# A recommendation tower on eight cores: 512-column sums, waits inside instructions, evenly spaced gathers, and the looked-up groups ahead of the gathered ones

**Trace summary.** One profiled execution on the slowest core, in us unless ns is written; L12 is line 12 of the kernel. 1 busy time (PEld: TensorE's weight loads), 2 busy tenths in 40 slices (PEclk: granted clock), 3 DMA queues, 4 the chain that ended last, 5 costly groups with the idle time before them and its releaser, 6 DMA issues.

```text
span 131.9 us, 3162 instructions; the slowest of 8 cores (117.9 to 131.9 us)
## 1 busy us (share of the span) xinstructions
PE 114.1 (87%) x1272; PEld 68.2 (52%) x1272; DVE 83.9 (64%) x82; ACT 47.7 (36%) x67; POOL 55.4 (42%) x84
## 2 busy tenths in 40 slices
PE   5929867697669976985989999999999999999993
PEld 4815333462335634634465565564555555558880
DVE  0069999682506798909458698888889888700110
ACT  4067497299950024939930420220200010020202
POOL 0889999888854490773828770000000000000000
PEclk9999999999955999999999999999999999999999
DMA  1799999999999961000000000000000000000000
GB/s 27 157 326 263 366 223 233 304 344 219 270 315 304 352 248 32 10 15 0 13 12 5 10 15 5 5 0 0 0 5 0 0 5 0 5 0 0 0 0 0
DMA packets 3919, 13.47 MB, mean 102 GB/s; under 512 B 1073, under 2 KB 1842, under 8 KB 3522
## 3 DMA queue, kind: packets, MB, share of 16 engines
q1 hardware_dynamic: 2624, 12.62, 32.1%
q0 software_dynamic: 1280, 0.66, 3.1%
q10 hardware_dynamic: 2, 0.00, 0.0%
HBM read 13.27 MB, written 0.00 MB: 101 GB/s over the span
## 4 chain that ended last, share of the span: by engine, by line
PE 68%; ACT 13%; issue 9%; DMA 6%; another core or an unknown queue 2%; SPq 1%; ACTq 0%
PE t_ps L610 21%; PE z_bank L651 18%; ACT one_hots L742 7%; PE turn_bank L673 6%; PE turn_bank L587 6%; DMA table<-hot_tables 6%; PE t_ps L587 5%; ACT one_hots L745 4%; PE z_bank L673 3%; PE t_ps L673 3%; PE t_ps L690 2%; PE turn_bank L600 2%; ACT emb L724 1%; PE t_ps L696 1%
## 5 line engine op out<-in xcount | busy, mean ns | idle before, releaser
L810 DVE TENSOR_TENSOR prod<-t_ps,emb 128x1024 f32<-128x1024 f32 x50 | 58.9, 1220 | 23.2 <-PE t_ps L610 14.0
L550 POOL DMA_INDIRECT gathered<-tbl,first x40 | 42.3, 1057 | 23.4 <-DVE prod L810 13.7
L610 PE MATMUL t_ps<-emb,w_sb 32*128 32x256 f32 (+1 forms) x400 | 34.4, 403 | 7.4 <-issue 4.0
L610 PEld LDWEIGHTS t_ps<-emb,w_sb 32*128 32x128 f32 (+1 forms) x400 | 22.5, 188 | 18.0 <-issue 17.0
L651 PE MATMUL z_bank<-prod,consts_sb 128*32 128x256 f32 x400 | 29.8, 394 | 0.2
L796 DVE TENSOR_SCALAR one_hots<-hot_idx,first 128x1024 f32<-128x1024 int32 x29 | 24.0, 896 | 7.3 <-DMA hot_idx<-hot_ids 6.2
L651 PEld LDWEIGHTS z_bank<-prod,consts_sb 128*32 128x32 f32 x400 | 13.1, 111 | 11.9 <-issue 6.7
L748 ACT COPY z<-z_bank 128x256 f32<-128x256 f32 x7 | 2.6, 372 | 45.2 <-PE z_bank L651 45.2
L742 ACT ACTIVATE one_hots<-hot_idx,first 128x1024 f32<-128x1024 int32 x15 | 17.1, 1139 | 4.7 <-DMA hot_idx<-hot_ids 4.7
L745 ACT ACTIVATE one_hots<-one_hots,first 128x1024 f32<-128x1024 f32 x15 | 17.2, 1149 | 1.4
L587 PE MATMUL t_ps<-one_hots,table 128*32 128x256 f32 x192 | 12.2, 382 | 5.3 <-DMA table<-hot_tables 2.9
(11 more groups left out here) (31 smaller groups left out, 41.2 us busy)
## 6 DMA issues: line engine op xcount, KB each, us to landing
hot_idx<-hot_ids SPq DMA_DIRECT2D x5, 512.0 KB, 6.1
w_sb<-w SPq DMA_DIRECT2D x1, 1792.0 KB
w_sb<-weights SPq DMA_DIRECT2D x1, 1664.0 KB
table<-hot_tables SPq DMA_DIRECT2D x3, 512.0 KB
w_sb<-weights SPq DMA_DIRECT2D x1, 1536.0 KB
table<-hot_tables SPq DMA_DIRECT2D x2, 640.0 KB
w_sb<-weights SPq DMA_DIRECT2D x1, 896.0 KB
gathered<-tbl,first POOLq DMA_INDIRECT x40
```

The lines of the kernel that those rows point to most:

```text
L550: nc.gpsimd.indirect_dma_start(gathered[:, i, t, DIM * q:DIM * (q + 1)], None, tables[ORDER[k]], bass.IndirectOffsetOnAxis(ap=idx[:, t, k: ...
L610: return nc.tensor.matmul(t_ps[:, s % T_RING, j, :], w_sb[rows, col:col + P], emb[rows, f // PER, :], start=True, stop=True)
L810: done = nc.vector.tensor_tensor(result, first, second.broadcast_to([P, 2, 2, ROWS]), ALU.mult)
```

**Timings so far.**

| | us |
|---|---|
| median of three runs | 134.11 (134.03 to 135.75) |
| the profiled execution: its own time | 133.43 |
| its span on the slowest core, core 1 | 131.9 |
| spans of cores 0 to 3 | 131.0, 131.9, 130.1, 131.8 |
| spans of cores 4 to 7 | 118.9, 118.0, 117.9, 119.5 |
| TensorE busy on core 1 | 114.1 (87%) |
| VectorE busy on core 1 | 83.9 (64%) |
| ScalarE busy on core 1 | 47.7 (36%) |

**Reference program.**

```python
e = jnp.stack([tbl_0[ids[:, 0]], ..., tbl_39[ids[:, 39]]], axis=1)      # (2048, 40, 32)
z = jnp.einsum('bke,kef,bkf->bk', e[:, I], W, e[:, J])                  # 780 pairs i < j
h = jnp.concatenate([z, dense_ctx], axis=1)                             # 796
h = jnp.maximum(h @ W_top1 + b_top1, 0.0)                               # 512
h = jnp.maximum(h @ W_top2 + b_top2, 0.0)                               # 256
y = h @ W_top3                                                          # 1
```

**Modification.**

- `KIND` becomes HHHHHGGGGG: groups 0 to 4 are looked up, 5 to 9 gathered.
- `drain_units` sums 512 columns per matmul (4 matmuls instead of 8 for two units). A round is now 16 units and fills two z blocks at once, in one PSUM bank; the last two units have a block of their own. ScalarE's copy and clearing are 512 wide, four copies and three clearings instead of seven and six.
- With the bank taken, quarter 1 of layer 1 can no longer be summed along the way: `LATE = (1, 3)`, both are summed in a unit's slot after the last fill.
- Waits that stood as instructions of their own stand in the first matmul (the one-hot of a look-up, the product of a fill, the drain), in ScalarE's copies and one-hots, VectorE's one-hots and GpSimd's memset. Layer 1 waits for `turn_free` only when a new group has come out.
- `PAUSE` is 480 columns instead of 240, and `GATHER_PACE` is set from an even spacing (`GATHER_EVERY`) instead of a distance in units.

```diff
-KIND = "HHHGHGGHGG"
+KIND = "HHHHHGGGGG"
...
+ROUND = 2 * P // (TILES * PER)
 SELS = P // (TILES * PER)
-BLOCK_STARTS = [*range(0, UNITS, SELS)]
+LAST = UNITS // ROUND * ROUND
+BLOCK_STARTS = [*range(0, UNITS, ROUND)]
...
-PAUSE = 240
+PAUSE = 480
+LATE = (1, 3)
...
-GATHER_BEHIND = 17
-GATHER_FIRST, GATHER_EACH, GATHER_LANDS = 15, 3.45, 10
+GATHER_EVERY, GATHER_BEHIND, GATHER_LANDS = 4.2, 8, 10
...
+GATHER_PACE = []
+for _j in range(BT * PER * len(COLD_AT)):
+    _time = START + GATHER_EVERY * _j - GATHER_BEHIND
+    _first = next(u for u in range(UNITS) if last_group(u) >= COLD_AT[_j // (BT * PER)])
+    GATHER_PACE.append(min(_first, len([t for t in PRODUCT_AT if t <= _time])))
...
-                slot_free(s[1])
...
+                if u >= T_RING:
+
+                    first._wait_ge(p_ready, u + 2 - T_RING)
...
-                pe.wait_ge(p_ready, u + 2)
-                for i in range(2):
-                    r = (u + i) % SELS
-                    for j in range(TILES):
-                        last = nc.tensor.matmul(z_ps[DIM * j:DIM * (j + 1), :], sel[:, r, :],
-                                                prod[:, (u + i) % PROD_RING, j, :], start=False,
-                                                stop=(u + i + 1 in BLOCK_ENDS), skip_group_check=True)
+                if u < LAST:
+                    r = u % ROUND // 2
+                    for c in range(4):
+                        last = nc.tensor.matmul(z_ps[DIM * c:DIM * (c + 1), :, :], sel[:, r, :],
+                                                prod[:, (u + c // 2) % PROD_RING, 2 * (c % 2):2 * (c % 2) + 2, :],
+                                                start=False, stop=(r == SELS - 1), skip_group_check=True)
+                        if c == 0:
+                            last._wait_ge(p_ready, u + 2)
```

More of the change, by code:

```diff
@@ L254, in gathered_at @@
     def gathered_at(self, i):
[L256 to L264, removed]
+        return START + GATHER_EVERY * (BT * PER * (i + 1) - 1) + GATHER_LANDS
     def product(self, s):
@@ L375, in take @@
                 m = self.next_layer1()[2]
-                if m == 3 and ("late",) not in self.slots:
+                if m in LATE and ("late",) not in self.slots:
                     self.slot("late")
@@ L417 @@
 _layer1 = [x[1:] for x in ORDERED if x[0] == "layer1"]
[L418 to L419 removed]
+FIRST_OF_Z = [next(x for x in _layer1 if x[0] in z_blocks(u)) for u in BLOCK_STARTS]
+FIRST_LATE, LAST_LATE = ([x for x in _layer1 if x[1] in LATE][i] for i in (0, -1))
 LAST_OF_QUARTER = [[x for x in _layer1 if x[1] == m][-1] for m in range(M1)]
@@ L554, in _ @@
                         before = BT * (PER * i + q) + t
+                        done = nc.gpsimd.memset(pause[:, :], 0.0)
                         if before:
-                            pool.wait_ge(paused, before)
-                        nc.gpsimd.memset(pause[:, :], 0.0).then_inc(paused, 1)
+                            done._wait_ge(paused, before)
+                        done.then_inc(paused, 1)
         @block.tensor
@@ L654, in drain_units @@
-                last.then_inc(drained, 1)
[L656 to L662, removed]
+                    pe.wait_ge(z_free, u // ROUND)
+                if u < LAST:
[6 more added lines that the diff above has]
+                            last._wait_ge(p_ready, u + 2)
+                else:
+                    pe.wait_ge(p_ready, u + 2)
+                    for r in range(2):
+                        for j in range(TILES):
+                            last = nc.tensor.matmul(z_ps[DIM * j:DIM * (j + 1), 0, :], sel[:, r, :],
+                                                    prod[:, (u + r) % PROD_RING, j, :], start=False, stop=(r == 1),
+                                                    skip_group_check=True)
@@ L671, in layer1 @@
                     if (k, m) in FIRST_OF_Z:
-                        pe.wait_ge(z_out, k + 1)
-                done = nc.tensor.matmul(h1_ps[m], *pair, start=(m == 3 and (k, m) == FIRST_OF_QUARTER[m]),
+                        pe.wait_ge(z_out, FIRST_OF_Z.index((k, m)) + 1)
+                done = nc.tensor.matmul(h1_ps[m], *pair, start=((k, m) == FIRST_LATE),
                                         stop=((k, m) == LAST_OF_QUARTER[m]), skip_group_check=True)
@@ L713, in _ @@
                     drain_units(*a)
-                elif step == "zout":
-                    blocks_out += 1
                 elif step == "layer1":
-                    layer1(*a, groups_out, blocks_out)
+                    new = a[1] not in LATE and groups_out > max(groups_waited, FIRST_GROUPS)
+                    layer1(*a, groups_out - FIRST_GROUPS if new else 0)
+                    groups_waited = groups_out if new else groups_waited
                 elif step == "layers23":
```

105 lines of the change are left out of this document (58 added, 47 removed).

**Forecast.** TensorE, elsewhere the three-slot ring, sets the steps; the first die loses 12.9 us more. Unit 48 at 103.0 + 21.9 = 124.9, + 3 loss = 127.9, with 1.5 around the span and 0.7 for the median: 130.0 us, range 126.2 to 138.0.

**After the run.** Run time went down by 5.0%.

The changed kernel takes **127.4 us** (median of 10, 126.84 to 130.83) against 134.06 us (10, 133.47 to 135.75): ratio **0.950, 95% interval 0.945 to 0.955**. I forecast 130.0 in a range of 126.2 to 138.0. The profiled execution took 127.72 us with a slowest span of 126.1. In some executions one die is granted a lower clock and ends more than 1% later than the other: the ratio and the medians of the changed kernel's variants leave these out, while the kernel before and its variants with the short memset stand so in nearly all of theirs, their first die at a mean clock of mostly 0.96 to 1.00, and are given with them.

What follows compares the result with a forecast made beforehand.

Steps and rivals of the forecast that it cites:

- all of it goes: Rival, chance 0.17: the first die's whole 12.9 us loss goes, giving 127.1 us.
- The first die's loss: Extra time on cores 0 to 3, put down to gather bursts beside ScalarE's one-hots: 3 us left of 12.9.
- Up to unit 8: Start to unit 8's fill, waiting for ScalarE's five one-hots: at 50.0 in place of 42.8, 7.2 us later.
- Unit 8 to unit 48: Main stage of 20 steps, 13 of 2.70 and 7 of 2.55: 53.0 us against 55.5 before.
- ring-bound: Main-stage steps with less for TensorE, where the ring of three slots sets the pace: 2.55 us each.
- Waits inside instructions: Waits moved into the instructions, priced on the 7 steps bound by the ring: 0, up to 0.7 us either way.
- The end: Behind the last fill, 23 matmuls of layer 1 in place of 20: 21.9 us, 1.3 more.
- The 512-column sums: Drains with half the instructions pass the same columns and save nothing: taken as 0, from 0 to -1 us.
- The gathers: Longer memset puts gathers 1.7 to 1.75 us apart, no group late; even spacing worth nothing on core 4.
- Half of it stays: Rival, chance 0.27: the early 7.2 us, lost during big loads, stay and only the late 5.7 go: 134.3 us.
- the loss stays: Rival, chance 0.21: first die slow for its cores' whole load, all 12.9 us stay: 140.0 us, or 137 partly hidden.

Runs made afterwards that it cites:

- a_pause: The changed kernel with the memset back at 240 columns in place of 480: 129.65 us, ratio to the kernel before 0.968.
- a_sep: The changed kernel with every wait that had moved into an instruction put back as an instruction of its own: 128.49 us.
- a_sums: The changed kernel with each drain matmul of 512 columns cut into two of 256 again: 127.47 us.
- a_mix: The changed kernel with memsets of 240 columns behind the first 14 gathers and 480 behind the other 26: 125.31 us.
- b_pause: The kernel before with only the memset that spaces the gathers changed, 480 columns in place of 240: 128.14 us.
- b_kind: The kernel before with only the order of groups changed, five looked-up ones ahead of five gathered ones: 139.05 us.
- b_probe: The kernel before with 1400 waits more on SyncE behind its last load, for a semaphore reached long ago: 138.54 us.

**Why the prediction was right, and where not.**

The sign and the range were right. But I forecast a gain of 4.1 us (134.1 to 130.0) and it was 6.7, so 127.4 lies under the forecast's own band of 128 to 131.5 and nearest to the rival "all of it goes" (127.1), to which I gave 0.17. **The step that failed is "The first die's loss": I took 3 us of 12.9 and it was 0** (the medians of the dies are 124.7 and 124.2, and the slowest core is on the second). With 0 there the sum is 124.9 + 2.2 = 127.1.

- **Up to unit 8.** 49.9 to 50.0 forecast, 50.55 measured on core 4. The size is right, the engine wrong: ScalarE's one-hots ended at 47.30, as worked out (it took them up at 36.09, behind group 3's copies, where I had 35.9 for the ids), but VectorE's at 49.28 and not "near 48", because each takes 0.94 and not 0.8. That price is the longer memset's, which I had counted at nothing. With the short one, in a_pause, the chain of core 4 does run over ScalarE's one-hots, from 34.83 on.
- **Unit 8 to unit 48.** 53.0 forecast, 52.1 measured. The steps of 2.70 are right. The ring-bound ones are 2.46 and not 2.55, which over 7 of them is 0.6 of the 0.9.
- **Waits inside instructions.** I took 0, at most 0.7. a_sep shows 1.0 behind unit 8 and 1.4 in the time: too small a term, and the bound too narrow. I had priced only the 7 ring-bound steps, and nothing ahead of unit 8.
- **The end.** 21.9 forecast; 126.1 - 104.00 = 22.1.
- **The 512-column sums.** 0 to -1 forecast; a_sums gives 0.1 behind unit 8 and 0.4 in the time. Right.
- **The gathers.** I expected 1.7 to 1.75 us apart and no group late; they were 1.63 at the least and none was late. "The even spacing is worth nothing on core 4" is wrong: the memset that makes it costs 1.75 us by a_mix, on all cores. The gain of the waits hid this, so that core 4's 124.9 met 124.8 is luck: two errors cancel.
- **The first die's loss.** The first half of my reason, the spacing of the gathers, is what b_pause and a_pause show in both directions. The second half, ScalarE's one-hots beside them, falls by b_kind and is not needed by b_pause. I did not see how steep it is between 1.43 and 1.63 us; b_probe shows it on SyncE's stream, 5.5 instructions per us against 11 to 12. Nor did I see that the other parts help: in the new order bursts cost 6 to 9 us behind unit 8 in the old form and 1 to 4 in the new one. Which of its parts does that (the waits, half the drain matmuls, the pace table) was not run apart.
- **"Half of it stays"** assumed the 7.2 us ahead of unit 8 come from loads and not from gathers. By b_pause most of it is the gathers' as well: product 8 starts at 44.5 to 48.0 on the first die with only the spacing changed.
- **The rival "the loss stays"** rested on a die slow under its load as a whole. The granted clock was 1.000 on cores 0 to 2 after, and the loss was gone although TensorE had the same columns to pass.

**Shown:** spacing the gathers takes the loss; on the first die SyncE's stream is held up to some 0.7 us at a time while gathers are issued, much more at 1.43 us between them than at 1.63, and not behind them; more instructions make it cost more, on that die alone. The kernel before lost on its first die in every execution recorded, on three chips.

TensorE's own stream shows the same stops. In the kernel before, ahead of the late product of the earlier trace rows, core 1 loads the weights of one drain in three pieces with 0.45 and 0.61 us between them, and the drain takes 2.23 us. Core 4 loads them in one piece, and the drain takes 1.07 (`PEld` is a weight load):

```profile
56.87 0.35 PEld L651 LDWEIGHTS z_bank<-prod,consts_sb 128*32 128x32 f32 x9
57.67 0.17 PEld L651 LDWEIGHTS z_bank<-prod,consts_sb 128*32 128x32 f32 x4 [0.45 <-issue]
58.45 0.16 PEld L651 LDWEIGHTS z_bank<-prod,consts_sb 128*32 128x32 f32 x3 [0.61 <-issue]
```

```profile
49.65 0.59 PEld L651 LDWEIGHTS z_bank<-prod,consts_sb 128*32 128x32 f32 x16
```

**Argued only:** that the 3 us by which TensorE's signals reach VectorE late are the same hold. They stand at the same time, on the same die, and vanish with it, but no run separates them.

**Open:** why one die only, and what fills up. The Trainium skill, "NOTIFIC — the notification-queue block", 7.1 Overflow, describes an internal pipeline for records that, when it is full, pushes back on its producers "rather than losing a record inside the block". A hold of every stream that grows with the number of instructions would look like that. But the traces agree in part at most, as on the first die records seem to be missing: core 1's view gives no landing time for its gathers and core 4's gives one, in the kernel before (first two lines) and also in the changed one, which has no loss:

```profile
gathered<-tbl,first POOLq DMA_INDIRECT x40
gathered<-tbl,first POOLq DMA_INDIRECT x40, 5.0
gathered<-tbl,first POOLq DMA_INDIRECT x40
gathered<-tbl,first POOLq DMA_INDIRECT x40, 2.4
```

No run here shows the block, and as every execution timed here was recorded, none shows whether the loss exists without records.

**What to carry to other kernels.**

Compare a core that nothing disturbs with the last core to end before pricing anything, and price a change on both: here the order of groups cost one die 5 us, while spacing the gathers took up to 13 from the other. When small gathers follow each other fast, try spacing them before moving work around; a few tenths of a microsecond can be worth ten. And look at what makes the space: a memset on GpSimd is paid by VectorE's one-hots, so space only where VectorE does something else.

**What the runs showed of the hardware.**

- On cores 0 to 3 gathers 1.43 us apart cost up to 13 us, at 1.63 us nothing in the changed kernel and up to 4 in the old one (core 3); cores 4 to 7 show no such wait at either spacing.
- On these cores an idle engine's instructions come at 67 to 133 per 10 us while gathers are issued and at 187 to 195 behind them, 0.05 us each (b_probe). In one trace 12 per us pass with gathers 1.68 us apart and 5.5 with gathers 1.43 apart.
- On core 1 of the kernel before, the weight loads of one drain stop twice, for 0.45 and 0.61 us; on core 4 the same loads don't stop.
- A VectorE one-hot of 128x1024 (int32 to f32) takes 0.73 us alone, 1.10 when it meets a GpSimd memset of 0.31 and 1.30 when it meets one of 0.51. Products, which read a bank, have a mean of 1.22 with either memset.
- A wait inside the first matmul of a fill lets it start 0.04 us after the product, one ahead of it 0.14.
